# Attention values of all four pairs made ahead of the loop, and the key remainders of the first pair moved to GpSimd

### What is the reference?

```python
qkv = (x @ w_qkv.T + b_qkv).reshape(b, n, 3, h, hd).transpose(2, 0, 3, 1, 4)
q, k, v = (qkv[0], qkv[1], qkv[2])
qgr, _ = jnp.linalg.qr(q)
kgr, _ = jnp.linalg.qr(k)
attn_grass = jnp.einsum('bhnd,bhmd->bhnm', qgr, kgr) ** 2 * grassman_scale
dots = jnp.einsum('bhnd,bhmd->bhnm', q, k)
a = jnp.concatenate([dots * scale, dots ** 2 * riem_scale, attn_grass], axis=1)
a = (a - bn_mean) * inv + bn_beta          # per map and head
a = jnp.einsum('oc,bcnm->bonm', conv_w, a) + conv_b
a = jax.nn.softmax(a, axis=-1)
out = jnp.einsum('bhnm,bhmd->bhnd', a, v)  # then a projection and a residual
```

### What was edited?

The value products of pairs 0 and 1 are made as one task of the front (one bank, 16 matmuls), those of pairs 2 and 3 right behind it in another bank; ScalarE copies both banks to SBUF, and GpSimd adds the bias: for pairs 0 and 1 in the front, for 2 and 3 in the slot of the loop in which the task stood. The loop so has nine side tasks a pair, and VectorE adds no bias. The three low remainders of the first pair's keys are subtracted by GpSimd in place of TensorE's products and ScalarE's copies. The two filling products behind M are gone. Task numbers and counts of semaphores follow.

```diff
--- before.py
+++ after.py
@@ -724,6 +724,7 @@
 
 
         FEATURES, FINISH = 10, 4
+        LOOP_TASKS = FEATURES - 1
 
         LAST_FINISH = 5
         NS, UNITS = 16, H // UH
@@ -745,7 +746,11 @@
 
             if p == 0:
                 return FEATURES
-            return 2 * FEATURES + (FEATURES + FINISH) * (p - 1)
+            return FEATURES + LOOP_TASKS + (LOOP_TASKS + FINISH) * (p - 1)
+
+        def loop_task(p, k):
+
+            return task_base(p) + k - (k > T_V)
 
         def first_finish(last):
 
@@ -754,10 +759,10 @@
         def slot_task(p, par, s, first, last, feature, finish):
 
             if s < FEATURES and not last:
-                feature(task_base(p) + s, s, p + 1, 1 - par)
+                feature(loop_task(p, s), s, p + 1, 1 - par)
             k = s - first_finish(last)
             if not first and 0 <= k < FINISH:
-                finish(task_base(p) + k + (0 if last else FEATURES), k, p - 1, 1 - par)
+                finish(task_base(p) + k + (0 if last else LOOP_TASKS), k, p - 1, 1 - par)
 
         def steps(p, s, do):
 
@@ -824,18 +829,20 @@
             minus_ready, expert_hi = sem("minus_ready"), sem("expert_hi")
             rest_ready, rest_free = sem("rest_ready"), sem("rest_free")
             REST_BANKS = (2, 1, 6)
-            FILL_BANK = 0
+            FILL_BANK = LATE_V_BANK = 0
             WALL_THIRDS = ((0, 348), (348, 696), (696, 2 * (E + E * C)))
             Y_FIRST = 256
             wlh_all, wll_all = wlh[:].rearrange("p a n -> p (a n)"), wll[:].rearrange("p a n -> p (a n)")
-            R_QS, R_K1, R_K2, R_K3, R_WALL, R_Y = 0, 1, 2, 3, 4, 7
-            RESTS_TAKEN = (1, 2, 3, 4, 5, 6, 7, 10, 11)
+            R_QS, R_WALL, R_Y = 0, 1, 4
+            RESTS_TAKEN = (1, 2, 3, 4, 7, 8)
 
             PIVOTS_DONE = 1 + 3 * (D - 1)
             SIGNS_BEGUN = PIVOTS_DONE + 13
             SIGNED = SIGNS_BEGUN + 4 * (D - 1) + 4
 
-            ka, v_raw = oT[:, 0, 0], oT[0:NT, 1, 1, PW - 4 * C:PW]
+            ka, v_raw = oT[:, 0, 0], (oT[0:NT, 1, 1, PW - 4 * C:PW], oT[0:NT, 0, 0, 0:4 * C])
+            v_later = prod[0:NT].rearrange("p i j k -> p (i j k)").rearrange("p (q n) -> p q n", q=NP - 2)
+            v_banks = sem("v_banks")
 
             def pieces(n):
 
@@ -991,6 +998,8 @@
 
                     def feature(count, k, q, par):
 
+                        if k == T_V and q:
+                            return
                         if k == T_Q1:
                             pe.wait_ge(zs_in[q], 64)
                         if q == 0 and k == T_K1:
@@ -1020,11 +1029,19 @@
                                                    m[:, b, n:n + 2, :].rearrange("p s c -> p (s c)"),
                                                    qs[:, b * N:(b + 1) * N], start=m is mbh, stop=m is mbl)
                         else:
+                            mm = pair_values(bank, (0, 1))
+                        mm.then_inc(side_ready, 1)
+
+                    def pair_values(bank, of):
+
+                        for n, q in enumerate(of):
+                            pe.wait_ge(zs_in[q], 64)
                             for t in range(4):
                                 for m in (whi, wlo):
-                                    mm = pe.matmul(ps[0:NT, bank, t * C:(t + 1) * C], zs[:, q, t * NT:(t + 1) * NT],
-                                                   m[:, V_V:V_V + C], start=m is whi, stop=m is wlo)
-                        mm.then_inc(side_ready, 1)
+                                    mm = pe.matmul(ps[0:NT, bank, (4 * n + t) * C:(4 * n + t + 1) * C],
+                                                   zs[:, q, t * NT:(t + 1) * NT], m[:, V_V:V_V + C],
+                                                   start=m is whi, stop=m is wlo)
+                        return mm
 
                     def finish(count, k, q, par):
 
@@ -1104,7 +1121,7 @@
                         u = s // 4
                         if s == 0:
 
-                            pe.wait_ge(kl_ready, FT * p) if p else pe.wait_ge(rest_free, RESTS_TAKEN[R_K3])
+                            pe.wait_ge(kl_ready, FT * (p + 1))
                         if s % 4 == 0:
 
                             pe.wait_ge(hi_ready, TILES * (UNITS * p + u) + FT)
@@ -1150,10 +1167,6 @@
                             mm = pe.matmul(dst, minus[0:rows, 0:rows], high, start=False, stop=True)
                         mm.then_inc(rest_ready, 1)
 
-                    def rest_of_k(n, m, ft):
-                        pe.wait_ge(kh_ready, m)
-                        rest(n, ((128, 0, kx[:, m - 1], fkh[:, 0, ft, :]),))
-
                     def prologue():
 
                         def product(k):
@@ -1197,11 +1210,9 @@
                         pe.wait_ge(side_free, PROLOGUE.index(T_K3) + 1)
                         rest(R_QS, ((128, 0, qa[:], qs[:]),))
                         product(T_V)
-                        rest_of_k(R_K1, 1, 2)
+                        pair_values(LATE_V_BANK, (2, 3)).then_inc(v_banks, 1)
+                        pe.wait_ge(expert_hi, 3)
                         pe.wait_ge(b_step, 1)
-                        rest_of_k(R_K2, 2, 0)
-                        rest_of_k(R_K3, 3, 1)
-                        pe.wait_ge(expert_hi, 3)
                         for n, (lo, hi) in enumerate(WALL_THIRDS):
                             rest(R_WALL + n, ((128, 0, packed["wall"][:, lo:hi], wlh_all[:, lo:hi]),))
                         y_bias = cst["y_bias"][0:Y_LOW + 1]
@@ -1209,8 +1220,8 @@
                         rest(R_Y + 1, ((Y_LOW + 1, 0, y_bias[:, Y_FIRST:], y_parts[:, Y_FIRST:]),))
                         pe.wait_ge(rest_free, RESTS_TAKEN[R_WALL + 2])
                         m_products(M_BANK, 2 * H, ident[0:BH, 0:2 * H], wide_ready)
-                        keep_busy(2, FILL_BANK)
                         product(T_G1)
+                        pe.wait_ge(v_banks, 2)
                         product(T_G2)
                         product(T_G3)
                         pe.wait_ge(rest_free, RESTS_TAKEN[-1])
...
@@ -1418,7 +1429,16 @@
                             n = PROLOGUE.index(T_V)
                             act.wait_ge(side_ready, n + 1)
                             act.wait_ge(side_free, n)
-                            nc.scalar.copy(v_raw, ps[0:NT, side_bank(T_V, 0), 0:4 * C]).then_inc(side_free, 1)
+                            for q in range(2):
+                                ins = nc.scalar.copy(v_raw[q], ps[0:NT, side_bank(T_V, 0), 4 * C * q:4 * C * (q + 1)])
+                            ins.then_inc(side_free, 1)
+
+                        def keep_late_v():
+
+                            act.wait_ge(v_banks, 1)
+                            act.wait_ge(spread_ready, 2)
+                            nc.scalar.copy(v_later, ps[0:NT, LATE_V_BANK, :].rearrange("p (q n) -> p q n", q=NP - 2)
+                                           ).then_inc(v_banks, 1)
 
                         def high_k(n, ft):
                             nc.scalar.copy(fkh[:, 0, ft, :], kx[:, n]).then_inc(kh_ready, 1)
@@ -1455,9 +1475,6 @@
                         act.wait_ge(loaded["wall"], 16)
                         nc.scalar.copy(wlh[:], wl).then_inc(expert_hi, 1)
                         keep_v()
-                        keep_rest(R_K1, fkl[:, 0, 2, :], every, tokens)
-                        keep_rest(R_K2, fkl[:, 0, 0, :], every, tokens)
-                        keep_rest(R_K3, fkl[:, 0, 1, :], every, tokens)
                         tile2(T_Q1, fq[:, 0, 2, :], qa)
                         for n, (lo, hi) in enumerate(WALL_THIRDS):
                             keep_rest(R_WALL + n, wll_all[:, lo:hi], every, slice(0, hi - lo))
@@ -1473,6 +1490,7 @@
                         act.wait_ge(side_free, PROLOGUE.index(T_V) + 1)
                         for n in range(3):
                             scaled(0, n, 0)
+                        keep_late_v()
                         for n, (m, rows) in enumerate(((mbh, 128), (mbl, C))):
                             act.wait_ge(piece_ready, n + 1)
                             nc.scalar.copy(m[0:rows, :, 1], m[0:rows, :, 0].bitcast(F32)).then_inc(twin_ready, 1)
@@ -1584,6 +1602,11 @@
                         if third == 2:
                             ins.then_inc(mb_ready, 1)
 
+                    def add_value_bias(q, raw):
+
+                        gp.tensor_tensor(vx[:, q % 2, :, :, 0:D], raw.rearrange("p (t h d) -> p t h d", t=4, h=H),
+                                         vb.rearrange("p (h d) -> p h d", h=H).unsqueeze(1).broadcast_to([NT, 4, H, D]), ALU.add)
+
                     def fill_unit(n, tile):
 
                         gp.memset(tile[UNIT_ROW:UNIT_ROW + 1], 1.0).then_inc(unit_row, 1)
@@ -1603,9 +1626,14 @@
                                 pool.wait_ge(mb_ready, q)
                             else:
                                 pool.wait_ge(lo_ready[True], lows(q - 1, tile_stepped(T_K3) - 1, True))
```

(25 more changed lines are left out.)

### Where does the old version spend its time?

The page is one execution under the profiler, slowest core; times in us unless marked ns, Lnnn a source line. Parts: engine busy times, 40 slices in busy tenths (PEclk is TensorE's granted clock), DMA queues, the critical chain, the costliest instruction groups (busy, mean ns, idle before and its releaser), DMA issues.

```text
span 306.4 us, 6838 instructions; the slowest of 8 cores (305.2 to 306.4 us)
## 1 busy us (share of the span) xinstructions
PE 286.0 (93%) x2519; PEld 256.7 (84%) x2520; DVE 257.7 (84%) x593; ACT 219.2 (72%) x447; POOL 188.5 (62%) x233
## 2 busy tenths in 40 slices
PE   6889998998999999999998999999999999899990
PEld 2678567788998988998998899899899998699990
DVE  2757978599999999999899999999999853678885
ACT  2558676857897796886877878688787877937440
POOL 6681002979466787567677756767475544257895
PEclk9999595599999999999999999999999999999996
DMA  7832000000000000000000000000000000000003
GB/s 144 279 78 61 1 2 0 2 1 0 2 0 2 0 4 2 0 2 0 2 0 3 0 3 0 3 2 0 3 0 2 3 0 0 2 3 0 2 7 59
DMA packets 6517, 5.19 MB, mean 17 GB/s; under 512 B 4589, under 2 KB 5973, under 8 KB 6485
## 3 DMA queue, kind: packets, MB, share of 16 engines
q1 hardware_dynamic: 5753, 4.19, 5.5%
q10 hardware_dynamic: 732, 0.58, 1.0%
HBM read 3.24 MB, written 0.51 MB: 12 GB/s over the span
## 4 chain that ended last, share of the span: by engine, by line
PE 61%; DVE 17%; issue 8%; POOL 8%; ACT 3%; DMA 3%; DVEq 0%; SPq 0%; POOLq 0%
PE ps L1066 26%; PE ps L988 7%; PE ps L1081 6%; POOL Fl L1574 5%; DVE fx L1771 4%; DVE Fh L1780 4%; PE ps L1096 4%; PE ps L1149 3%; DVE nmax L1867 2%; PE ps L1019 2%; DMA chan<-in_chan 2%; PE ps L1013 2%; PE ps L1188 1%; PE ps L985 1%; PE ps L1044 1%
## 5 line engine op out<-in xcount | busy, mean ns | idle before, releaser
L1574 POOL TENSOR_TENSOR Fl<-fx,Fh 128x496 fp32r<-128x496 f32 x81 | 103.2, 1280 | 66.8 <-DVE Fh L1780 59.5
L1066 PE MATMUL ps<-fkh,Fh 128*124 128x248 f32 x384 | 72.2, 297 | 0.6 <-ACT Fh L1428 0.3
L1771 DVE SCALAR_TENSOR_TENSOR fx<-fg,mix,ps 128x496 f32<-128x496 f32 x96 | 68.9, 720 | 2.0 <-ACT ps L1288 1.9
L1066 PE MATMUL ps<-fkh,Fl 128*124 128x248 f32 x384 | 66.7, 283 | 3.0 <-POOL Fl L1574 3.0
L1288 ACT ACTIVATE ps<-fq,mix 128x496 f32<-128x496 f32 x96 | 65.3, 683 | 1.3 <-DVE fx L1771 1.1
L1066 PE MATMUL ps<-fkl,Fh 128*124 128x248 f32 x384 | 65.6, 280 | 0.0
L1352 ACT ACTIVATE prob<-ps,nmax 124x248 f32<-124x248 f32 x128 | 52.6, 464 | 14.5 <-DVE nmax L1867 14.3
L1066 PEld LDWEIGHTS ps<-fkh,Fl 128*124 128x124 f32 x384 | 53.9, 188 | 4.6 <-POOL Fl L1574 4.5
L1066 PEld LDWEIGHTS ps<-fkh,Fh 128*124 128x124 f32 x384 | 54.6, 189 | 3.6 <-issue 1.4
L1780 DVE CAST Fh<-fx 128x496 fp32r<-128x496 f32 x90 | 55.1, 612 | 0.0
L1066 PEld LDWEIGHTS ps<-fkl,Fh 128*124 128x124 f32 x384 | 53.9, 188 | 0.0
(11 more groups left out here) (266 smaller groups left out, 497.5 us busy)
## 6 DMA issues: line engine op xcount, KB each, us to landing
xt<-in_x SPq DMA_DIRECT2D x3, 224.0 KB, 6.3
late<-in_late SPq DMA_DIRECT2D x1, 644.0 KB, 10.2
oT<-in_wall SPq DMA_DIRECT2D x1, 520.0 KB, 11.1
zs<-zh SPq DMA_DIRECT2D x8, 62.0 KB, 2.1
zs<-zl SPq DMA_DIRECT2D x8, 62.0 KB, 2.2
out_dram<-h_all SPq DMA_DIRECT2D x4, 112.0 KB
wf<-in_wf SPq DMA_DIRECT2D x1, 416.0 KB, 8.9
weights<-in_weights SPq DMA_DIRECT2D x1, 256.0 KB, 7.2
```

The costliest lines, as they stand in the source:

```text
L1066: mm = pe.matmul(dst, F_[:, u % 2, o, ft, b * N + t * NT:b * N + (t + 1) * NT], k_[:, par, ft, b * N:(b + 1) * N], start=n == 0, stop=n == ...
L1574: gp.tensor_tensor(Fl[:, u % 2, o, ft, :], fx[:, k % 4], Fh[:, u % 2, o, ft, :].bitcast(F32), ALU.subtract).then_inc(lo_ready[True], 1)
L1771: nv.scalar_tensor_tensor(out=fx[:, k % 4], in0=fg[:, (par + shift) % 2, ft, :], scalar=mix[:, 1, ft, head:head + 1], in1=part(n), op0=ALU ...
```

### What were the times without the change?

| what | before |
|---|---|
| time, median of 3 | 308.15 us (308.12 to 309.21) |
| the profiled execution | 308.24 us; span of its slowest core 306.4 us |
| busy share of the span: PE, DVE, ACT, POOL | 93%, 84%, 72%, 62% |
| 28 to 36 us: busy PE, DVE, ACT, POOL; granted clock | 8.00, 7.27, 6.34, 0.50 us; 0.75 |
| 36 to 44 us | 7.96, 7.08, 5.02, 0.00 us; 0.83 |
| 44 to 52 us | 6.93, 5.53, 5.48, 0.96 us; 0.60 |
| 52 to 66 us | 13.30, 10.80, 9.49, 12.97 us; 0.62 |
| 120 to 180 us (loop) | 58.08, 57.05, 48.09, 43.24 us; 1.00 |
| value task of the first loop slots on PE, from 68.42 us | 0.86 us to the next product |
| bias add of the values: DVE in the loop, POOL in the front | 0.41 us (three), 0.72 us (one) |

### What did the forecast say?

VectorE's decomposition was taken to set the front's pace up to about 44 us, then the G products behind M up to GpSimd's first lows. Gains of 0.9 us (front) and 1.0 us (loop) sum to 1.9 us: 306.2 us, range 304.0 to 308.9.

### Did it help?

Change in run time: +1.1%.

The kernel with the change takes 312.65 us, the median of 4 runs (311.84 to 313.87), beside 308.68 us (308.12 to 309.54) for the kernel before: a ratio of 1.0111 over the runs, 95% interval 1.0071 to 1.0151 (the two medians divide to 1.0129, inside it). It is slower, by a little over 1%. The profiled execution took 311.84 us; its cores span 307.6 to 310.0 us, where those of before lay within 305.2 to 306.4 us.

What follows compares the result with a forecast made beforehand.

Steps and rivals of the forecast that it cites:

- The price of the products, and TensorE 2 us ahead: Front, before M: three key remainders off, 24 small value matmuls added at 3.8 us; TensorE about 2 us ahead.
- ScalarE starts earlier, and the late copy takes back 0.6 us: Front: first scaled tiles about 1.2 us earlier, late value copy 0.6 us ahead of twins; G about 0.5 us earlier.
- GpSimd's adds and key lows end before the first lows are due: Front: two value adds (0.72 us each) and three key lows (about 1.37 each) take 44 to 50 us on GpSimd.
- The loop gains 1.0 us: Loop, three pairs: at most 2.6 us saved, mostly becoming a longer wait for GpSimd's lows; 1.0 us counted for all three.
- The way to slower: Front: clock drops before M, costing 1.1 us; late copy holds twins, 0.6 us; no loop gain: 309.8 us; slower chance 0.14.

### Why was the prediction wrong?

The forecast was 306.2 us (304.0 to 308.9), a gain; the time was 312.65 us, a loss of 1.1%. The main cause is the value products of pairs 2 and 3, which the change sets in front of the M products on TensorE, while it runs at 1.2 GHz there. With them and their copy left out, the ratio to the kernel before fell from 1.0111 to 1.0041, and the first Grassmann product went from 47.97 us back to 46.16 us (46.19 before; medians of the cores). The second cause is in the loop, a fall of TensorE's clock that follows a longer wait for GpSimd. With eight idle products in the emptied slot no core had this fall, and together the two removed the whole loss: 0.9991.

*The price of the products, and TensorE 2 us ahead.* This is the step that failed. The prediction took eight value products at 1.28 us, as they stood in the trace of before, so 24 more at 3.8 us, against three key remainders of over 2 us each (the third had taken 1.81 us), and had TensorE reach M 2 us earlier. On the slowest core the 32 products took 6.46 us, 0.207 us apart at 1.2 GHz: 5.2 us more than the eight. The 1.28 us had been measured across a fall of the clock. The key remainders, 33.09 to 39.20 us before, saved 6.1 us, so up to there the exchange still gained 0.9 us. But the work behind it lost 2.6 us: the expert remainders and biases ran from 38.59 to 45.35 us (6.76 us, mostly at 1.2 GHz), where before they took 4.19 us (39.20 to 43.39, at 2.4 GHz). With 0.3 us from a later start, that makes M 1.96 us late, where 2 us of slack had been counted on. So the sizes that failed are the price of the products and that of the work behind them, and both failed by the clock: in another execution one core ran the same 32 products at 2.4 GHz in about 3.5 us, and there M waited for VectorE as forecast and the first Grassmann product began at 46.10 us. The limit passed from VectorE, whose idle time before the pieces of M rose from 1.21 to 3.50 us, to TensorE.

The Trainium skill, "TensorE: Matmul & The Clock Gate", section "LDWEIGHTS (loading the stationary operand)", prices a weight load by its columns, columns / 1.2 in ns; for the 124 columns here that is an estimate of 103 ns. The spacing in the trace agrees at 2.4 GHz, where the products of the loop were 0.11 us apart before (each load is recorded with 0.19 us, and the loads overlap); at 1.2 GHz the measured 0.207 us decides.

*ScalarE starts earlier, and the late copy takes back 0.6 us.* The copy was priced rightly (0.59 us, which puts 0.5 us more between M and the first Grassmann product). The early start did not come: ScalarE waits for the biases, and these came from TensorE 2 us late. Together, on the slowest cores of the two profiles, the Grassmann products start 2.44 us later (49.12 for 46.68) instead of 0.5 us earlier.

*GpSimd's adds and key lows end before the first lows are due.* Right: they took 1.41 and 3.61 us from 43.64 us and ended at 48.62, and the first low began at 54.20 (1.37 us had been counted for each key low, 1.20 were measured). With the key lows alone moved to GpSimd the kernel took 0.9974 of its time (0.9951 to 0.9997).

*The loop gains 1.0 us.* Wrong. That most of the saved products would become a wait for GpSimd was foreseen; that on the slowest core all of it would, and what comes behind the wait, was not. The next pair's Grassmann products start when GpSimd has its last piece of M, 25.71 us behind those of the front on the slowest core of either profile, and TensorE now waits 1.86 us there. In the loop the clock of all eight cores fell to 1.2 GHz for 3.4 us, in six within 2.5 us of this wait and in two behind the third pair's wait of 0.9 us; before, three cores had such a fall. The fall is what costs: at the third pair the two cores with it lost 1.7 us, the six with the same wait and no fall 0.1 us. With the slot filled again the wait was 0.35 us, no core had one, and the ratio was 1.0080 in place of 1.0111, intervals that overlap; with the late values out as well, the same fill brought 1.0041 to 0.9991, intervals that don't.

*The way to slower.* The prediction's own road to a loss was a slow clock in M and the late copy, 309.8 us. The copy was real. The clock was slow ahead of M and not in M, whose 48 products took 1.57 us (1.64 before); and the loop's part was not in it.

*The two filling products behind M*, which the change takes out, were the strongest rival. Put back, they kept the clock at 2.4 GHz to 53 to 54 us in four of eight cores, and the time was 312.51 us, ratio 1.0111 as with the change: not the cause.

What stays open is how the front's loss divides between the 16 products and the copy, other than by the timeline (about 0.5 us for the copy, the rest ahead of M), why on some cores the fall of the clock comes at the third pair and not at the first, and why with waits of up to 1.85 us three of eight cores had none in the kernel without the late values.

### What carries over to other kernels?

Take a product's price from a stretch at the clock it will run at, and add the price of everything behind it that the same clock reaches: here the work behind the added products lost 2.6 us of its own. Work taken off an engine that then waits for another saves nothing (0.86 us here, which became a wait); look at what releases the next instruction, and at whether the clock falls behind the longer wait. Moving work from a loop to a front pays only while the front's engine has slack up to its join: here the key lows alone, moved from TensorE to GpSimd, cost nothing (0.9974), and the values on top used the slack up.

### What did the runs show of the hardware?

In most cores short waits of TensorE were followed by a fall of its clock. With the change a wait of 1.83 to 1.86 us between dense products was followed within a few us by 3.4 us at 1.2 GHz in six of eight cores, and in the other two cores this came behind two waits of about 0.9 and 0.64 us, 2 us apart, at the third pair. Before, three cores showed it behind a wait of 1.45 us. In the two kernels with eight idle products in the emptied slot, whose waits in the loop were 1.01 us at most, none of 16 cores did. It did not come every time: in the kernel without the products of pairs 2 and 3, and in the one with eight wide products in their place, three of eight cores had a wait of 1.52 to 1.85 us and no fall.

In the front, eight products of 512 columns in place of 16 of 64 had the clock back at 37.8 to 40.3 us in seven cores, where the small ones kept it at 1.2 GHz to 40.7 to 44.2 us, though in neither do TensorE's rows show a gap over 0.25 us from 32 to 42 us. On the one core where they ran at 2.4 GHz (the run with the two fills put back), the 32 small products followed each other every 0.11 us in place of 0.207.
